# The residual add and the row statistics move from the norm into the sublayers

**Profiler page.** How to read it: one execution, slowest core, us unless ns; L and a number is a source line. 1 busy time by engine, 2 the same in 40 slices (tenths; PEclk the granted TensorE clock), 3 DMA queues, 4 the chain that set the end, 5 groups by cost and what they waited for, 6 DMA issues and landing times. The chain is left out here.

```text
span 3839.5 us, 92409 instructions
## 1 busy us (share of the span) xinstructions
PE 3243.1 (84%) x38586; PEld 2291.8 (60%) x38586; DVE 2620.1 (68%) x4531; ACT 1956.7 (51%) x3506; POOL 1276.5 (33%) x844
## 2 busy tenths in 40 slices
PE   7575898999999998766559668999999987999996
PEld 4454656777777776631123345666666665677774
DVE  5424485666666666369977777888888875777763
ACT  1331344555655554359961234666566653445552
POOL 1102204555555553410021236656665641100000
PEclk9686898999999999787868889999999998999997
DMA  1023301000000000720000211121211101000000
GB/s 41 5 72 89 125 1 40 10 1 1 10 1 1 2 1 7 249 76 1 1 5 1 64 54 48 44 61 33 55 55 35 35 22 45 10 20 20 11 2 12
DMA packets 88711, 131.16 MB, mean 34 GB/s; under 512 B 18450, under 2 KB 60106, under 8 KB 87532
## 3 DMA queue, kind: packets, MB, share of 16 engines
q1 hardware_dynamic: 85292, 119.03, 10.9%
q0 software_dynamic: 3008, 6.23, 0.4%
HBM read 86.63 MB, written 10.94 MB: 25 GB/s over the span
## 5 line engine op out<-in xcount | busy, mean ns | idle before, releaser
L2847 POOL TENSOR_TENSOR wide_probs<-wide_probs,wide_factor 128x1024 f32<-128x1024 f32 x128 | 239.8, 1895 | 310.9 <-ACT wide_factor L2808 310.9
L2804 ACT ACTIVATE wide_probs<-wide_ps_s,wide_nm 128x1024 f32<-128x1024 f32 (+1 forms) x256 | 237.4, 927 | 172.0 <-DVE wide_nm L2889 152.3
L175 POOL TENSOR_TENSOR model_Y<-model_Y,model_X 128x512 f32<-128x512 f32 x12 | 15.2, 1270 | 930.0 <-POOLq L66 930.0
L2355 ACT ACTIVATE narrow_probsT<-narrow_ps 128x512 f32<-128x512 f32 (+1 forms) x448 | 220.2, 580 | 133.9 <-PE narrow_ps L2259 131.5
L2884 DVE TENSOR_REDUCE wide_nm<-wide_ps_s 128x1 f32<-128x1024 f32 x128 | 156.0, 1219 | 193.6 <-PE wide_ps_s L2690 193.6
L3993 POOL TENSOR_TENSOR local_turn<-local_turn 128x1024 f32<-128x1024 f32 x96 | 226.8, 2369 | 156.1 <-DVE local_turn L4051 155.3
L2409 DVE TENSOR_REDUCE narrow_part<-narrow_ps 128x1 f32<-128x512 f32 x384 | 242.4, 685 | 45.7 <-PE narrow_ps L2242 42.9
L3202 DVE TENSOR_TENSOR bonds_strain<-peri_in_moved 128x1568 f32<-128x1568 f32 (+15 forms) x128 | 250.4, 2037 | 1.1 <-PEq L66 1.1
L2702 PE MATMUL wide_ps<-model_ident,wide_probs 128*128 128x128 f32 (+1 forms) x1664 | 238.9, 274 | 10.8 <-DVE wide_probsT L2894 9.1
L2242 PE MATMUL narrow_ps<-second_KQ 32*128 32x512 f32 x768 | 242.0, 653 | 1.2 <-ACT second_KQ L2326 1.0
L3256 PE MATMUL bonds_ps<-bonds_act_of,bonds_out 128*32 128x400 f32 (+15 forms) x1024 | 140.3, 674 | 112.8 <-ACT bonds_act_of L3224 112.6
(11 more groups left out here) (652 smaller groups left out, 8345.5 us busy)
## 6 DMA issues: line engine op xcount, KB each, us to landing
moe_w<-in_L_ffn_w SPq DMA_DIRECT2D x62, 512.0 KB, 4.8
local_V<-local_V SPq DMA_DIRECT2D x96, 128.0 KB
e_wqkv<-in_L_ffn_qkv SPq DMA_DIRECT2D x6, 1536.0 KB, 6.7
local_V<-local_V SPq DMA_DIRECT2D x144, 64.0 KB
context_rows<-in_ctx SPq DMA_DIRECT2D x8, 768.0 KB
e_keys<-in_ctx_T SPq DMA_DIRECT2D x6, 800.5 KB, 4.5
e_source<-in_ctx_T SPq DMA_DIRECT2D x4, 800.5 KB, 4.9
second_source<-in_ctx_T SPq DMA_DIRECT2D x4, 800.5 KB, 6.2
```

Source lines behind the costliest of these rows:

```text
L2355: act.activation(probsT[0:high, c % PROBS, h, 0:wide], bank[0:high, 0:wide], ACT.Exp).then_inc(t_taken_act.sem, 1)
L2804: act.activation(probs[:, n % 2, h, lo:hi], ps_s[h][:, 0:hi - lo], ACT.Exp, bias=nm[:, n % 2, h, 2 * half:2 * half + 1], scale=1.0, accum_ ...
L2847: pool.tensor_tensor(v, v, factor[:, n // 4 % 2, j:j + 1].broadcast_to([P, CUT]), ALU.mult).then_inc(lowered[i].sem, 1)
```

**Starting point.**

- time, median of 3 (range): 3849.61 us (3846.64 to 3859.21)
- the profiled execution's span: 3839.5 us
- PE busy: 3243.1 us (84%)
- DVE busy: 2620.1 us (68%)
- ACT busy: 1956.7 us (51%)
- POOL busy: 1276.5 us (33%)

**Computes.**

```python
def _layernorm(x, axis=-1, eps=1e-05):
    m = jnp.mean(x, axis=axis, keepdims=True)
    v = jnp.var(x, axis=axis, keepdims=True)
    return (x - m) / jnp.sqrt(v + eps)
...
x = _layernorm(x + _L0_attn_ref(x, ...), axis=-1)     # gated delta rule
x = _layernorm(x + _L0_xattn_ref(x, ctx_1024, ...), axis=-1)   # two-way attention over 1,601 keys
x = _layernorm(x + _L0_ffn_ref(x, ...), axis=-1)      # 8 experts, top 2
...                                                   # L1: sparse attention, cosine attention, 24 experts
...                                                   # L2: windowed bonds, top-32 attention, 6-layer local transformer
...                                                   # L3: linear recurrence, double attention, ternary FFN
```

**Change tried.** The add of X happens where a sublayer writes Y, and the statistics of a tile are taken there too, in a tensor that lives as long as the model. `post_norm` begins with `bn_aggr`, and its fill is 12 transposes. Where a sublayer added an output bias in its last step, GpSimd now adds the bias to X earlier, and the last step adds X. In the expert layers X is added to `base` once more after the loop over tiles. The two last sublayers whose result is a scaled product, and the norm at the end of the cosine attention, use a fused multiply and add. Context lines are cut; the declarations of the counters and places that do the same again are left out.

```diff
@@ -91,6 +91,7 @@
         self.eps = place.sbuf("eps", [P, 1])
+        self.stats = place.sbuf("stats", [P, NT, 6])
@@ -146,21 +147,31 @@
+def add_rows(dve, m, lo, hi, src):
+
+    return dve.tensor_tensor(m.Y[:, lo:hi, :], src, m.X[:, lo:hi, :], ALU.add)
+
+
+def row_stats(dve, m, lo, hi):
+
+    dve.drain()
+    for t in range(lo, hi):
+        dve.bn_stats(m.stats[:, t, :], m.Y[:, t, :])
+
+
 def post_norm(m, early, last=False):
     HALF = NT // 2
-    FILL = 24
+    FILL = 12
     with ExitStack() as ctx:
         place = Place(nc, ctx, "norm")
-        stats = place.sbuf("stats", [P, NT, 6])
         mv = place.sbuf("mv", [P, NT, 2])
         ps_f = place.psum("ps_f", [P, BANK])
-        added = place.counter("added")
         var_ready = place.counter("var_ready")
@@ -170,22 +181,10 @@
-        @block.gpsimd
-        def _(pool):
-            pool.tensor_tensor(m.Y[:, HALF:, :], m.Y[:, HALF:, :], m.X[:, HALF:, :], ALU.add).then_inc(added.sem, 1)
-
         @block.vector
         def _(dve):
-            dve.tensor_tensor(m.Y[:, 0:HALF, :], m.Y[:, 0:HALF, :], m.X[:, 0:HALF, :], ALU.add)
-            dve.drain()
-            for t in range(HALF):
-                dve.bn_stats(stats[:, t, :], m.Y[:, t, :])
-            dve.wait_ge(added.sem, added.nth(1))
-            for t in range(HALF, NT):
-                dve.bn_stats(stats[:, t, :], m.Y[:, t, :])
-            dve.drain()
             for t in range(NT):
-                ins = dve.bn_aggr(mv[:, t, :], stats[:, t, :])
+                ins = dve.bn_aggr(mv[:, t, :], m.stats[:, t, :])
             ins.then_inc(var_ready.sem, 1)
@@ -276,9 +275,12 @@
             dve.wait_ge(turned.sem, turned.nth(1))
+            if norm is None:
+                for t in range(0, NT, 4):
+                    add_rows(dve, m, t, t + 4, ps[:, t * P:(t + 4) * P].rearrange("p (t d) -> p t d", d=D))
+                row_stats(dve, m, 0, NT)
+                return
             dve.tensor_copy(m.Y[:, :, :], ps[:, :].rearrange("p (t d) -> p t d", d=D))
-            if norm is None:
-                return
             dve.drain()
@@ -986,7 +988,8 @@
                 dve.wait_ge(y_made.sem, y_made.nth(half + 1))
-                dve.tensor_copy(m.Y[:, 4 * half:4 * half + 4, :], ps_s[:, half, :].rearrange("p (t d) -> p t d", d=D))
+                add_rows(dve, m, 4 * half, 4 * half + 4, ps_s[:, half, :].rearrange("p (t d) -> p t d", d=D))
+                row_stats(dve, m, 4 * half, 4 * half + 4)
@@ -1211,6 +1215,9 @@
             if choose:
+                pool.wait_ge(w_in.sem, w_in.nth(16 * early.small))
+                pool.tensor_tensor(m.X[:, :, :], m.X[:, :, :], out_bias[:, :].rearrange("p (o d) -> p o d", o=1).broadcast_to([P, NT, D]), ALU.add)\
+                    .then_inc(biased.sem, 1)
                 for n in range(NT - 1):
@@ -1263,12 +1270,13 @@
             if choose:
+                dve.wait_ge(biased.sem, biased.nth(1))
                 for half in range(2):
                     slot = full(dve, ("wo", half, 0))
-                    ins = dve.tensor_tensor(m.Y[:, 4 * half:4 * half + 4, :], slot.rearrange("p (t d) -> p t d", d=D),
-                                            out_bias[:, :].rearrange("p (o d) -> p o d", o=1).broadcast_to([P, 4, D]), ALU.add)
+                    ins = add_rows(dve, m, 4 * half, 4 * half + 4, slot.rearrange("p (t d) -> p t d", d=D))
                     if half == 0:
                         ins.then_inc(taken.sem, 1)
+                    row_stats(dve, m, 4 * half, 4 * half + 4)
@@ -1349,7 +1363,8 @@
                     mm = pe.matmul(ps_z[:, t // 4, (t % 4) * P:(t % 4 + 1) * P], c_q2cT[:, t * P:(t + 1) * P], W_l[:, 3, :], start=True, stop=True)
-                mm.then_inc(y_ready.sem, 1)
+                    if t % 4 == 3:
+                        mm.then_inc(y_ready.sem, 1)
@@ -1396,10 +1411,14 @@
                 dve.wait_ge(first_taken.sem, first_taken.nth(1))
-                dve.tensor_tensor(m.Y[:, :, :], m.Y[:, :, :], b_l[:, :].rearrange("p (o d) -> p o d", o=1).broadcast_to([P, NT, D]), ALU.add)
+                dve.wait_ge(biased.sem, biased.nth(1))
+                add_rows(dve, m, 0, NT, m.Y[:, :, :])
                 dve.drain()
-                dve.wait_ge(y_ready.sem, y_ready.nth(1))
-                dve.tensor_tensor(m.Y[:, :, :], m.Y[:, :, :], ps_z[:, :, :].rearrange("p h (t d) -> p (h t) d", d=D), ALU.add)
+                for half in range(2):
+                    here = m.Y[:, 4 * half:4 * half + 4, :]
+                    dve.wait_ge(y_ready.sem, y_ready.nth(half + 1))
+                    dve.tensor_tensor(here, here, ps_z[:, half, :].rearrange("p (t d) -> p t d", d=D), ALU.add)
+                    row_stats(dve, m, 4 * half, 4 * half + 4)
@@ -1729,6 +1748,9 @@
                     dve.tensor_copy(yt[:, t - 2, :], ps_y[:, t % 2, 0:D]).then_inc(y_ready.sem, 1)
+            dve.drain()
+            dve.tensor_tensor(base[:, :, :], base[:, :, :], m.X[:, :, :], ALU.add)
+            dve.drain()
             for half in range(2):
@@ -1736,6 +1758,7 @@
                     dve.scalar_tensor_tensor(m.Y[:, t, :], back[:, 1, t, :], gate[:, t, 1:2], m.Y[:, t, :], ALU.mult, ALU.add)
+                row_stats(dve, m, half * 4, half * 4 + 4)
@@ -2174,6 +2198,10 @@
                 pool.drain().then_inc(following_cleared.sem, 1)
+            if not a.columns:
+                pool.wait_ge(loaded.sem, loaded.nth(LOADS))
+                pool.tensor_tensor(m.X[:, :, :], m.X[:, :, :], rows[:, D:].rearrange("p (o d) -> p o d", o=1).broadcast_to([P, NT, D]), ALU.add)\
+                    .then_inc(biased.sem, 1)
@@ -2441,9 +2469,9 @@
                     else:
-                        dve.tensor_tensor(m.Y[:, TB * b:TB * b + TB, :], bank[:, 0:T].rearrange("p (t d) -> p t d", d=D),
-                                          rows[:, D:].rearrange("p (o d) -> p o d", o=1).broadcast_to([P, TB, D]), ALU.add)\
-                           .then_inc(s_taken.sem, 1)
+                        dve.wait_ge(biased.sem, biased.nth(1))
+                        add_rows(dve, m, TB * b, TB * b + TB, bank[:, 0:T].rearrange("p (t d) -> p t d", d=D)).then_inc(s_taken.sem, 1)
+                        row_stats(dve, m, TB * b, TB * b + TB)
@@ -2956,10 +2984,11 @@
             for t in range(NT):
-                dve.tensor_scalar(m.Y[:, t, :], m.Y[:, t, :], mv[:, t, 0:1], rstd[:, t:t + 1], ALU.subtract, ALU.mult)
+                dve.scalar_tensor_tensor(m.Y[:, t, :], m.Y[:, t, :], mv[:, t, 0:1], gain[:, :], ALU.subtract, ALU.mult)
             dve.drain()
             for t in range(NT):
-                dve.tensor_tensor(m.Y[:, t, :], m.Y[:, t, :], gain[:, :], ALU.mult)
+                dve.scalar_tensor_tensor(m.Y[:, t, :], m.Y[:, t, :], rstd[:, t:t + 1], m.X[:, t, :], ALU.mult, ALU.add)
+            row_stats(dve, m, 0, NT)
@@ -3571,7 +3601,8 @@
             dve.wait_ge(y_ready.sem, y_ready.nth(1))
-            dve.tensor_copy(m.Y[:, HALF:, :], ps_w[:, 0, :].rearrange("p (t d) -> p t d", d=D))
+            add_rows(dve, m, HALF, NT, ps_w[:, 0, :].rearrange("p (t d) -> p t d", d=D))
+            row_stats(dve, m, HALF, NT)
@@ -4209,8 +4240,9 @@
             for t in range(NT):
-                dve.tensor_scalar(m.Y[:, t, :], ps_y[:, t // 4, (t % 4) * P:(t % 4 + 1) * P], ms[:, t:t + 1], None,
-                                  ALU.mult)
+                dve.scalar_tensor_tensor(m.Y[:, t, :], ps_y[:, t // 4, (t % 4) * P:(t % 4 + 1) * P], ms[:, t:t + 1], m.X[:, t, :],
+                                         ALU.mult, ALU.add)
+            row_stats(dve, m, 0, NT)
...
```

More of the change, by code:

```diff
@@ L1068, in context_attention @@
         ones_ready = place.counter("ones_ready")
+        biased = place.counter("biased")
         q_ready = place.counter("q_ready")
@@ L1325, in bidaf, with _ @@
             y_ready = place.counter("y_ready")
+            biased = place.counter("biased")
             block = ctx.enter_context(nc.Block())
+            @block.gpsimd
+            def _(pool):
+                pool.tensor_tensor(m.X[:, :, :], m.X[:, :, :], b_l[:, :].rearrange("p (o d) -> p o d", o=1).broadcast_to([P, NT, D]), ALU.add)\
+                    .then_inc(biased.sem, 1)
             @block.tensor
@@ L3556, in _ @@
                 if kind == "final":
-                    dve.tensor_copy(m.Y[:, 0:HALF, :], ps_w[:, i % 4, :].rearrange("p (t d) -> p t d", d=D)).then_inc(bank_taken.sem, 1)
+                    add_rows(dve, m, 0, HALF, ps_w[:, i % 4, :].rearrange("p (t d) -> p t d", d=D)).then_inc(bank_taken.sem, 1)
+                    row_stats(dve, m, 0, HALF)
                     continue
@@ L4330, in _ @@
             for t in range(NT):
-                dve.tensor_scalar(m.Y[:, t, :], ps_y[:, t // 4, (t % 4) * P:(t % 4 + 1) * P], rms_h[:, t:t + 1], None,
-                                  ALU.mult)
+                dve.scalar_tensor_tensor(m.Y[:, t, :], ps_y[:, t // 4, (t % 4) * P:(t % 4 + 1) * P], rms_h[:, t:t + 1], m.X[:, t, :],
```

(2 more changed lines are left out.)

**Forecast.** Each of twelve norms was taken as a serial block between two barriers, with nothing overlapping. Saved: 43 - 15 (statistics) - 5 (table loads) - 7 (loads and SyncE) = 16 us, so 3834 us, range 3820 to 3845.

**Effect.** New time over old: 0.9962, so close to no change.

The changed kernel takes 3839.51 us (median of 20 runs, 3818.75 to 3856.36), the kernel before 3852.84 us (median of 20, 3828.95 to 3889.87). The ratio is 0.9962, 95% interval 0.9944 to 0.998: faster by 14.6 us by the ratio, 13.3 us by the medians. A single pair of runs can show the opposite, and the two profiled ones do (spans of 3839.5 before and 3844.3 after), so the comparison has to be made piece by piece.

A forecast was written before the change was run, and what follows sets the result against it.

The forecast's parts named there:

- some 43 us of work: Front of twelve norms: 3.62 us of residual add and statistics before the first aggregation, removed twelve times, 43.4 us.
- Statistics in the tails: Sublayers' tails: most statistics come back, 0.5 to 2.0 us exposed per sublayer, about 1 for expert layers; together about 15 us.
- counted at nothing: Sublayers' last steps: adds replace copies or bias adds of the same shape (0.69 us for half the rows), costing nearly nothing.
- Table loads: Eight norms: the root waits for a 1.28 us table load instead of 0.65 us of aggregation; 0.6 us each, 5 us.
- the twelve fill transposes fit into the time left: In the shortened norms: the fill of twelve transposes fits into the remaining time; no cost was given.
- Loads and SyncE: SyncE issues ahead of two expert layers cost 4 us, late weights and keys elsewhere about 3 us.
- The other side: SyncE queue and late key loads take back most norms' gain, statistics delay a lock-step tail: 3855 us; slower: 0.04.

**Why the prediction was right, and which of its steps were not.**

The forecast was 16 us saved (3834 us, range 3820 to 3845); measured were 13.3 us by the medians (3852.84 to 3839.51 us) and 14.6 by the ratio.

**The main cause.** Of some 43 us of work that stood ahead of the aggregation in twelve norms, about 14 came off the stretches around the norms, and they came from the residual add. Two further terms, in the sublayers, are told below. In the kernel before, the add and the statistics took 3.6 us from the block's start; with the change the aggregation begins at once (43.6 us become 0.7 over the twelve). Of this, 17.3 us came back as statistics in the tails, 7.4 us between the aggregation and the finished XT, and 4.5 us as waits for loads and SyncE: 42.9 - 17.3 - 7.4 - 4.5 = 13.7 us (159.0 against 172.7 us for all stretches from a sublayer's last matmul to the next one's first). With the add moved and the statistics put back at the front of the norm, those stretches took 155.2 us, less than the 159.0 of the whole change. Moving the add gained 17.5 us, moving the statistics lost 3.8. The short fill is part of both kernels and no help in this: with 12 fill transposes and nothing else changed the kernel before had 175.4 us in those stretches.

**Why the add is worth so much.** In the norm before it took 1.8 us on DVE, while GpSimd added its own half in 1.27. In the sublayer it is 0.69 us for the same shape and replaces a copy of 0.69. The trace of the kernel before shows the wait: GpSimd starts at 201.84 and ends at 203.11, DVE starts at 201.85 and ends at 203.66, 0.55 later. In the same trace a subtraction of the same shape, with both inputs in SBUF too but GpSimd idle, took 0.69 us (timeline of the last sublayer):

```profile
3781.93 0.69 DVE L4304 TENSOR_TENSOR ternary_wq<-ternary_wq,e_w 128x512 f32<-128x512 f32 x1
```

By the Trainium skill, SBUF — State Buffer, section "Who interferes with whom", a DVE instruction with two inputs in SBUF contends with a GpSimd instruction that reads SBUF, and the shared port pair is an exclusive lock; the trace agrees, with 1.8 us beside GpSimd against 0.69 without it. In the changed kernel one DVE add of all eight tiles from SBUF took 1.22 us with GpSimd idle. By these rows splitting the add over two engines was 0.6 us slower in each norm than leaving it all to DVE, an estimate, as no kernel did so; some 7 of the 17.5 us could then have been had in the norm itself.

**Statistics in the tails, forecast 15 us: measured 17.3.** The step was right where rows come at the end (1.7 to 1.8 us each in the recurrence, the ternary layer and behind the local transformer) and where they come by halves (0.9 us, 0.6 in the two narrow attentions, 0.4 in the two-way attention), a little low for the cosine attention (2.3 against 1.9). It was too low for the expert layers, forecast 1 us each and measured 2.8 and 2.6. Both halves of the experts' rows are there before DVE has worked off the first, so nothing hides the first four tiles' statistics. And a new wait appeared, here in the timeline of the changed kernel at the end of the first expert layer (start us, us, engine, line, operation):

```profile
418.38 1.23 DVE L1752 TENSOR_TENSOR moe_base<-moe_base,model_X 128x1024 f32<-128x1024 f32 x1
418.57 1.87 POOL L1612 DMA_INDIRECT back_L_ffn<-moe_yt,moe_xt  x1 [0.54 <-DVE moe_yt L1750]
```

The add of X to `base` was counted at nothing, as DVE waits for the rows there. But GpSimd's issue of the last scatter takes 1.87 us beside it, against 0.96 elsewhere, and DVE gets the rows 6.8 us after that issue began instead of 5.8.

**Table loads, forecast 5 us: the sum was too small and the reason half right.** The root does start 0.6 us later in the norms that load its table, 1.28 us being longer than the aggregation. But with all eight loads moved into the sublayers the stretches shrank by 0.3 us only (158.8 us; 1.8 us less from the aggregation to XT, most of it waited for elsewhere). The step that failed was "the twelve fill transposes fit into the time left". It gave them no time of their own. In the kernel before, 24 of them took 2.81 us in the first norm, at a granted clock of 1.00, and 5.35 us in the tenth, at 0.50, where the add and the statistics ahead of the aggregation covered all but the end of them. In the changed kernel, at a granted clock of 0.5, the lower of TensorE's two levels (1.2 and 2.4 GHz), the twelve take 2.79 us, and the first tile, ready after 1.7 to 2.3 us, queues behind them and is mostly turned at that clock too. From the aggregation to XT that made 7.4 us more over all norms, where 5 were forecast. With 24 in the changed kernel's fill the stretches took 172.6 us and the whole gain in them was gone; with none the 7.4 us fell by 0.6 only, as the transposes of x then ran at the low clock themselves.

**Loads and SyncE, forecast 7 us: measured 4.5.** The mechanism was right and the size too large. The first sublayer after a norm waits for its keys (2.0 us lost), the two expert layers for SyncE's issues (1.0 and 1.3 us, forecast 2 each), the sparse attention for its small loads (0.4); elsewhere nothing was lost. Ahead of the first expert layer SyncE's issues took 5.8 us with the change instead of 6.7.

**What the forecast left out.** Two terms in the sublayers, of opposite sign. The last sublayer, between its own matmuls, took 45.4 us in three traces of kernels without the change and 35.0 to 35.4 in seven with it. The windows of TensorE show what differs (stretch in us, busy us and count, granted clock, DMA share, GB/s), before:

```profile
3790.00:3800.00 10.00, 8.59 (x26) 0.97 0.01 2
3800.00:3812.00 12.00, 12.00 (x62) 0.53 0.00 0
3812.00:3824.00 12.00, 12.00 (x59) 0.50 0.01 1
```

and after, the same work:

```profile
3806.00:3810.00 4.00, 3.90 (x6) 0.50 0.00 0
3810.00:3819.00 9.00, 7.59 (x30) 1.00 0.01 2
3819.00:3831.00 12.00, 12.00 (x111) 1.00 0.01 1
```

In 12 us of a TensorE that is busy throughout, 62 matmuls before and 111 after. No instruction of this sublayer was changed between its matmuls. The full clock now comes later against the work, 14.0 us after the sublayer's first matmul instead of 11.3, and is held through the long last run of matmuls; before, it fell to 0.5 just ahead of that run. The same goes for all ten traces: the full clock came at 11.3 to 11.4 us in the three without the moved add and at 13.0 to 14.3 in the seven with it, whatever their fill and wherever their statistics. TensorE had short waits just ahead of the run in both (8.59 us busy of 10, 7.59 of 9). That a shift of the work against the clock's steps is enough for this was not tried by itself.

Against these 10 us stands the rest. 13.3 = 14.0 (mean of two traces each, 173.1 and 159.1) + 10.2 - 10.9: the other sublayers must have become some 11 us longer, and with the ratio's interval (7.7 to 21.6 us saved) that is anything from 3 to 17. One piece of it goes with the length of the fill: the local transformer took 882.1 to 883.5 us in three traces with 24 fill transposes (two of the kernel before, one of the changed kernel with 24) and 888.0 to 894.1 in five with 12 (one of the kernel before with 12, four with the add moved); with none, and with eight more behind those of x, it took 885.1 and 885.2. Going from 24 to 12 thus lengthened it by 6 to 12 us in either kernel, though going to none did not. Why is open: the granted clock in it was 0.99 both in the trace that took 883.3 and in the one that took 894.1.

For the rest the evidence is mixed. Halving the fill alone made the kernel before slower by 35 us (0.9%); but eight more transposes in each norm of the changed kernel, behind those of x, brought nothing (3836.99 against 3836.34 us). With 24 ahead of them it took 3830.01 us, 22 us under the kernel before (interval 10 to 35), though its stretches around the norms (172.6 us) had gained nothing; its ten runs fall into two groups, 3811.72 to 3833.75 and 3859.34 to 3888.06. So the 14 us are shown in the stretches and not by whole times. With 12 transposes in both, the kernel before took 3884.98 us and the changed one 3836.34 and 3839.51: the short fill cost the one more than the other, and the 13 us are what is left of the moved work and the shorter fill together. That the total came so near the forecast is thus partly luck: two missed terms of about 10 us cancelled.

**The other side.** The way to a slower kernel, loads and late statistics eating the whole gain, was real in kind and took 29 of 43 us.

**What to carry to other kernels.**

Before work is moved off a serial stretch, split it: the part that replaces an instruction of the same length at its new place (here an add in place of a copy) is gained for the most part (here 17.5 of the 22.6 us that the add took up at the front of twelve norms), and the part that is merely done elsewhere on the same engine comes back, unless it waits there anyway. When a serial block is shortened, list what ran beside it (a table load, a clock fill, weight loads, DMA issues), because each can become the new end, and with two of them side by side removing one alone gains next to nothing. Before work is split over DVE and GpSimd, look at what either takes alone. Judge a change of 0.4% by the stretches that repeat from trace to trace, and measure the fill by itself before its length is changed along with something else.

**What the runs showed of the hardware.**

- Twelve short transposes fewer in each of eleven norms cost the kernel before 35 us of 3850 (ratio 1.0092), almost all of it in sublayers between the norms, at a mean granted clock of 0.899 to 0.902 instead of 0.911 to 0.918. In that kernel the fill was worth far more than the few microseconds that it spans; in the changed kernel no such price was found in the whole time.
- The stretches around the norms repeated within 0.9 us between two traces of one kernel, the long sublayers between them differed by 14.6 us before and 17.2 us after, with the same instructions. The masked attention ahead of the second-last norm took 535.3 us at a granted clock of 0.97 in one trace of the kernel before and 548.7 us at 0.94 in the other. The Trainium skill, TensorE: Matmul & The Clock Gate, Part 1, says that the default is the throttled clock, that activity releases it, and that the same kernel sees a different number of slow matmuls from run to run; the two granted clocks of the masked attention agree with the last point. The last sublayer repeated instead: 45.4 us in both traces of the kernel before, 35.3 and 35.2 in those of the changed one.
- A DVE add of 128x512 float32 from two SBUF tensors took 1.80 us beside a GpSimd add that took 1.27 us, and an operation of the same shape 0.69 us with GpSimd idle.
- A GpSimd indirect DMA issue took 1.87 us instead of 0.96 beside a DVE add of two SBUF tensors, once in each of the two expert layers.
